# One core, two attention-plus-expert layers: scores contract over 64 rows, two head slots in the two row halves of TensorE

**Trace summary.** One profiled execution on the slowest core, in us unless ns is written; L12 is line 12 of the kernel. 1 busy time (PEld: TensorE's weight loads), 2 busy tenths in 40 slices (PEclk: granted clock), 3 DMA queues, 4 the chain that ended last, 5 costly groups with the idle time before them and its releaser, 6 DMA issues.

```text
span 784.5 us, 10039 instructions
## 1 busy us (share of the span) xinstructions
PE 682.9 (87%) x3461; PEld 492.2 (63%) x3461; DVE 387.4 (49%) x837; ACT 274.4 (35%) x490; POOL 228.9 (29%) x246
## 2 busy tenths in 40 slices
PE   4888886899989999999937897885789999799994
PEld 3546564678856666666625555664568888578883
DVE  7545544573353333333246545528663435953444
ACT  4444453533311111111123453462543333143321
POOL 6003353037301221221242012344361332632310
PEclk9999999999999999999977999997999999999998
DMA  2000048574412212212140000004011121012100
GB/s 75 0 3 4 3 153 330 229 270 150 161 62 41 40 29 42 41 28 42 20 108 0 1 3 3 3 3 161 2 41 40 41 81 66 16 41 80 68 1 27
DMA packets 20880, 49.15 MB, mean 63 GB/s; under 512 B 2401, under 2 KB 13793, under 8 KB 20833
## 3 DMA queue, kind: packets, MB, share of 16 engines
q1 hardware_dynamic: 16752, 43.37, 16.1%
q0 software_dynamic: 4080, 5.15, 3.9%
HBM read 37.82 MB, written 10.43 MB: 62 GB/s over the span
## 4 chain that ended last, share of the span: by engine, by line
PE 75%; DVE 13%; ACT 5%; issue 3%; DMA 2%; POOL 1%; SPq 0%; DVEq 0%; ACTq 0%
PE PB L1270 10%; PE PB L1571 10%; PE PB L1271 10%; PE PB L1272 10%; PE PB L1621 7%; PE PB L1660 5%; PE PB L1579 2%; PE PB L1348 2%; PE PB L1413 2%; PE PB L1392 2%; PE PB L1394 2%; DVE XNP L814 2%; PE PB L1614 2%; PE PB L1369 2%; PE PB L1349 1%
## 5 line engine op out<-in xcount | busy, mean ns | idle before, releaser
L379 POOL TENSOR_TENSOR W1L<-W1R,W1H 128x1024 fp32r<-128x1024 f32 (+1 forms) x28 | 51.8, 1854 | 109.6 <-ACT W1H L517 109.6
L1571 PE MATMUL PB<-WE,XGT 128*128 x184 | 82.9, 593 | 0.5 <-DVE XGT L1076 0.5
L462 POOL DMA_INDIRECT total<-RY,out_row x23 | 36.0, 1566 | 154.3 <-DVE RY L1124 154.3
L608 ACT ACTIVATE P<-PB 128x512 f32<-128x512 f32 x96 | 50.3, 596 | 60.7 <-PE PB L1394 60.6
L409 POOL TENSOR_SCALAR_AFFINE_SELECT P<-P 128x256 f32<-128x256 f32 x64 | 28.0, 441 | 119.4 <-ACT P L608 117.2
L678 ACT ACTIVATE RHT<-PB 128x512 f32<-128x512 f32 x23 | 13.7, 597 | 140.4 <-PE PB L1614 140.4
L1621 PE MATMUL PB<-WE,RHT 128*128 x230 | 55.7, 389 | 0.8 <-ACT RHT L678 0.8
L1212 DVE TENSOR_TENSOR XM<-SK,PB 128x512 f32<-128x512 f32 x28 | 19.2, 686 | 73.8 <-PE PB L1272 42.2
L1571 PEld LDWEIGHTS PB<-WE,XGT 128*128 128x128 f32 x184 | 33.3, 190 | 33.9 <-issue 33.8
L517 ACT ACTIVATE XKh<-XK 128x512 fp32r<-128x512 f32 x42 | 26.5, 632 | 78.2 <-DVE XK L1218 77.0
L1621 PEld LDWEIGHTS PB<-WE,RHT 128*128 128x128 f32 x230 | 41.8, 190 | 12.5 <-issue 7.7
(11 more groups left out here) (272 smaller groups left out, 1744.4 us busy)
## 6 DMA issues: line engine op xcount, KB each, us to landing
WE<-in_we SPq DMA_DIRECT2D x16, 960.0 KB
W1R<-in_w SPq DMA_DIRECT2D x14, 768.0 KB, 4.4
WR<-in_w SPq DMA_DIRECT2D x10, 384.0 KB, 3.5
slots<-empty SPq DMA_DIRECT2D x1, 2990.0 KB, 12.6
XG<-slots SPq DMA_DIRECT2D x23, 130.0 KB, 2.1
X<-in_x SPq DMA_DIRECT2D x4, 256.0 KB, 4.3
total<-X SPq DMA_DIRECT2D x1, 1024.0 KB, 4.7
X<-total SPq DMA_DIRECT2D x4, 256.0 KB, 3.7
```

The source lines that it names most:

```text
L379: g.tensor_tensor(dst, src, f32(hi), ALU.subtract).then_inc(sem(then), 1)
L462: g.indirect_dma_start(out=total0, out_offset=bass.IndirectOffsetOnAxis(ap=out_row[:, i % 4:i % 4 + 1], axis=0), in_=RY[:, i % 2, :], in_o ...
L608: a.activation(dst, src, ACT.Exp, scale=D ** -0.5).then_inc(sem("exp"), 1)
L1571: last = mm(PB[3 * (j % 2) + n][:], XGT[:, j % 2, kt, :], cols_of(ev, kt * WGU + n * 512, 512), start=kt == 0, stop=kt == KT - 1)
```

**Starting point.**

| what | before |
|---|---|
| time, median of 3 (lowest, highest) | 788.79 us (787.02, 788.89) |
| profiled execution: its own time, its span | 786.21 us, 784.5 us |
| mean granted TensorE clock of the span | 0.97 |
| busy in the span: TensorE, VectorE, ScalarE, GpSimd | 682.9, 387.4, 274.4, 228.9 us |
| TensorE weight loads in the span | 492.2 us |
| chain that ended last: TensorE, VectorE, ScalarE | 75%, 13%, 5% of the span |

**Task.**

```python
q = einsum('bse,hed->bhsd', x, Wq) + bq            # 16 heads, 16 features each
k, v = ...                                          # 4 groups, repeated for 4 heads each
scores = einsum('bhqd,bhkd->bhqk', q, k) / sqrt(d)
scores = where(causal, -inf, scores)                # no key behind its query
out = einsum('bhqk,bhkd->bhqd', softmax(scores), v)
x = x + attention(layernorm(x)); x = x + ffn(layernorm(x))   # twice, with other weights
```

**Modification.** Keys are kept once (KS without the slot axis), in both row halves; a slot's scores contract over its own 64 rows, and the products of the two slots are issued alternately, each slot into a bank of its own. Two steps share the units of early and late queries: three units of two banks each per pair of steps, for the maxima and again for the exponentials. The mask of the maxima is added by two products per slot over 64 rows. The keys' second replications are gone (26 replications per layer), and all copies are ScalarE's. Sixteen replications are issued ahead of the loop and ten inside its first four pairs of steps. The ten extra products ahead of the loop are gone. Removed lines that the listing above shows are left out in the last part of the diff.

```diff
-AHEAD = G + 1
...
 REP = [(h, what, n) for h in range(NC)
-       for what, n in [(w, m) for g in range(G) for w, m in (("K0", g), ("K1", g), ("Q", 2 * g), ("Q", 2 * g + 1))]
-       + [("V", 0)]]
-REP_ACT = sum(what != "K1" for _, what, _ in REP)
-REP_DVE = sum(what == "K1" for _, what, _ in REP)
-N_CONST = 6 + E
+       for what, n in [(w, m) for g in range(G) for w, m in (("K", g), ("Q", 2 * g), ("Q", 2 * g + 1))] + [("V", 0)]]
+NREP = len(REP) // NC
+REP_BANKS = (2, 3, 7, 0, 1, 2, 3, 7, 0, 1, 2, 3, 2,
+             3, 2, 3, 2, 3, 2, 3, 3, 3, 2, 2, 2, 3)
+N_SEL = 6
+UNITS = 3 * B * G // 2
+N_CONST = 8 + E
...
-        causal = sb("causal", [128, 4, 128], BF16)
-        ones = sb("ones", [128, 2, 128], F32R)
+        rotated = sb("rotated", [128, 2, 128], BF16)
+        identb = rotated[:, 0, :]
+        causal = sb("causal", [128, 2, 128], BF16)
+        ones = sb("ones", [128, 128], F32R)
+        MX = sb("MX", [128, 2, 2, NH])
-        KS = at(0, "KS", [128, G, 2, T], F32R)
+        KS = at(0, "KS", [128, G, T], F32R)
...
-        SEL = at(80, "SEL", [128, 3 * 2 * G * 128], F32R)
+        SEL = at(80, "SEL", [128, 2 * 2 * G * 128], F32R)
         SELQ = SEL[:, 0:2 * G * 128].rearrange("p (z n c) -> p z n c", z=2, n=G)
-        SELK = SEL[:, 2 * G * 128:].rearrange("p (s z n c) -> p s z n c", s=2, z=2, n=G)
-        stgh = [at(96, "stgh0", [128, 3, C], F32R), at(122, "stgh1", [128, 3, C], F32R)]
-        stgl = [at(102, "stgl0", [128, 3, C], F32R), at(128, "stgl1", [128, 3, C], F32R)]
+        SELK = SEL[:, 2 * G * 128:].rearrange("p (z n c) -> p z n c", z=2, n=G)
+        P1 = at(88, "P1", [128, 2, 2, 4, 128])
+        stgh = [at(96, "stgh0", [128, 3, C], F32R), at(16, "stgh1", [128, 3, C], F32R)]
+        stgl = [at(102, "stgl0", [128, 3, C], F32R), at(22, "stgl1", [128, 3, C], F32R)]
...
             def stacked(l):
                 for i in range(3):
                     qkv_high(l, 0, i)
-                qkv_high(l, 1, 0)
-                replicated(l, 0, 0, 8)
-                qkv_high(l, 1, 1)
-                replicated(l, 0, 8, 12)
-                qkv_high(l, 1, 2)
-                replicated(l, 0, 12, 17)
-                replicated(l, 1, 0, 4)
+                replicated(l, 0, NREP)
+                for i in range(3):
+                    qkv_high(l, 1, i)
                 neg_max(l, 0)
-                replicated(l, 1, 4, 17)
+                replicated(l, NREP, NREP + 3)
...
+                for n in range(B * G // 2):
+                    r = NREP + 3 * (n + 1)
+                    on_all_queries(2 * n)
+                    if r < len(REP):
+                        replicated(l, r, r + 1)
+                    on_late_queries(n)
+                    if n:
+                        values_out(n - 1)
+                    if r + 1 < len(REP):
+                        replicated(l, r + 1, r + 3)
+                    if n % 2 and (n + 1) // 2 < B:
+                        neg_max(l, (n + 1) // 2)
+                    on_all_queries(2 * n + 1)
...
-            def keep_warm(n):
-                for _ in range(n):
-                    mm(PB[7][:], identb[:], causal[:].rearrange("p h k -> p (h k)"), start=True, stop=True)
-            def replicate(l, h, first, last_):
-                for n in range(17 * h + first, 17 * h + last_):
-                    _, what, k = REP[n]
-                    if n >= 2:
-                        by_act, by_dve = rep_taken(n - 1)
-                        pe.wait_ge(sem("rep_act"), REP_ACT * l + by_act)
-                        if by_dve:
-                            pe.wait_ge(sem("rep_dve"), REP_DVE * l + by_dve)
-                    else:
+            def replicate(l, first, last_):
+                for n in range(first, last_):
+                    h, what, k = REP[n]
+                    bank = PB[REP_BANKS[n]]
+                    before = [m for m in range(n) if REP_BANKS[m] == REP_BANKS[n]]
+                    if before:
+                        pe.wait_ge(sem("rep_act"), len(REP) * l + before[-1] + 1)
+                    if n == 0:
                         pe.wait_ge(sem("xt_lo"), 4 * (2 * l) + 4)
-                        pe.wait_ge(sem("sel"), 8 * (l + 1))
-                    bank = PB[2 + n % 2]
+                        pe.wait_ge(sem("sel"), N_SEL * (l + 1))
+                    if n == NREP + 9:
+                        pe.wait_ge(sem("att"), 8 * l + 1)
                     if what == "V":
+                        if h:
+                            pe.wait_ge(sem("att"), 8 * l + 2)
                         pe.wait_ge(sem("kvf"), 2 * l + h + 1)
                         for t in range(4):
                             last = nc.tensor.transpose(bank[:, tsl(t)], KVF[:, h, tsl(t)], ident[:])
                         last.then_inc(sem("rep_mm"), 1)
                         continue
-                    i = 0 if what[0] == "K" else 1 + k // G
+                    i = 0 if what == "K" else 1 + k // G
                     pe.wait_ge(sem("qkv_hi"), 6 * l + 3 * h + i + 1)
                     pe.wait_ge(sem("qkv_lo"), 6 * l + 3 * h + i + 1)
                     m = QKV_ORDER[i]
-                    pick_high = SELQ[:, 0, k % G, :] if what == "Q" else SELK[:, int(what[1]), 0, k, :]
-                    pick_low = SELQ[:, 1, k % G, :] if what == "Q" else SELK[:, int(what[1]), 1, k, :]
-                    mm(bank[:], pick_high, stgh[h][:, m, :], start=True, stop=False)
-                    mm(bank[:], pick_low, stgl[h][:, m, :], start=False, stop=True).then_inc(sem("rep_mm"), 1)
+                    sel = SELQ if what == "Q" else SELK
+                    mm(bank[:], sel[:, 0, k % G, :], stgh[h][:, m, :], start=True, stop=False)
+                    mm(bank[:], sel[:, 1, k % G, :], stgl[h][:, m, :], start=False, stop=True).then_inc(sem("rep_mm"), 1)
             def attention(l):
...
+                rows_of = (slice(0, 64), slice(64, 128))
+                def built(st):
+                    pe.wait_ge(sem("rep_act"), len(REP) * l + NREP * (st // (2 * G)) + 3 * (st % G) + 3)
+                def banks_for_max(unit):
+                    return [PB[A_BANKS[(2 * unit + slot) % 3]] for slot in range(2)]
+                def max_taken(unit, slot):
+                    if unit >= 2 or (unit == 1 and slot):
+                        pe.wait_ge(sem("max"), 48 * l + 2 * unit + slot - 2)
+                def scores_late(st):
+                    unit, b, g = 3 * (st // 2) + st % 2, st // G, st % G
+                    q, banks = b * S + 128, banks_for_max(unit)
+                    built(st)
+                    if unit % 6 == 1 and unit > 6:
+                        pe.wait_ge(sem("nm_lo"), 4 * l + unit // 6)
+                    for j in range(2):
+                        for slot, r in enumerate(rows_of):
+                            if j == 0:
+                                max_taken(unit, slot)
+                            mm(banks[slot][:, j * S:(j + 1) * S], QS[r, 2 * g + j, q:q + 128], KS[r, g, b * S:(b + 1) * S],
+                               start=(j == 0), stop=False)
+                    for c in range(2):
+                        for slot, r in enumerate(rows_of):
+                            last = mm(banks[slot][:].rearrange("p (j k) -> p j k", j=2)[:, :, 128:256], rotated[r, c, :],
+                                      causal[r, c, :].unsqueeze(1).broadcast_to([64, 2, 128]), start=False, stop=(c == 1))
+                            if c:
+                                last.then_inc(sem(f"a_mm{slot}"), 1)
+                def scores_early(n):
+                    unit, b = 3 * n + 2, n // 2
+                    q, banks = b * S, banks_for_max(unit)
+                    for i in range(4):
+                        g, j = 2 * (n % 2) + i // 2, i % 2
+                        for slot, r in enumerate(rows_of):
+                            if i == 0:
+                                max_taken(unit, slot)
+                            mm(banks[slot][:, tsl(i)], QS[r, 2 * g + j, q:q + 128], KS[r, g, q:q + 128],
+                               start=(i == 0), stop=False)
+                    for c in range(2):
+                        for slot, r in enumerate(rows_of):
+                            last = mm(banks[slot][:].rearrange("p (j k) -> p j k", j=4), rotated[r, c, :],
+                                      causal[r, c, :].unsqueeze(1).broadcast_to([64, 4, 128]), start=False, stop=(c == 1))
+                            if c:
+                                last.then_inc(sem(f"a_mm{slot}"), 1)
                 def transposed_max(b):
...
+                    pe.wait_ge(sem("max"), 48 * l + 12 * (b + 1))
                     for qt in range(2):
...
+                        last = nc.tensor.transpose(PB[A_BANKS[2]][0:16, tsl(qt)], MX[:, b % 2, qt, :], ident[:])
                     last.then_inc(sem("max_T"), 1)
...
+                def banks_for_exp(unit):
+                    return [PB[B_BANKS[(2 * unit + slot) % 3]] for slot in range(2)]
```

(168 more changed lines are left out.)

163 lines of the change are left out of this document (34 added, 129 removed).

**Effect.** Run time went down by 4.0%.

The changed kernel takes 756.21 us (median of 4, 753.97 to 759.42) against 787.9 us of the kernel before (median of 4): a ratio of 0.9603, with a 95% interval of 0.9565 to 0.9640. Its profiled execution took 753.97 us with a span of 752.2 us.

The account below looks back on a forecast made before the run. TensorE was taken to bound both changed stretches. 12 us per layer ahead of an even loop gives 24 us for two layers, plus a few for replications hidden in waits: 757 us, between 738 and 778.

Parts of the forecast that it names:

- Ahead of the loop it forecast 12 us less per layer: Stacked-layout stretch before the step loop: 18 fewer replications at 0.70 us are 12.6 us, taken as 12 us per layer.
- The ten extra products were priced at 2.2 us: Ahead of the loop: dropping ten 512-column warm-up matmuls, about 2.2 us at 0.24 us for a second matmul.
- replications hidden in waits: Whole kernel: a few us of gain added to the 24 us for two layers, for replications hidden in waits.
- The loop would come out even: Step loop: pairs gain 3.5 us and batch ends perhaps 2, against about 5 for ten replications inside.
- gain of the row halves: Step loop: two steps fall from 7.34 to 6.9 us with halves side by side; eight pairs gain 3.5 us.
- ten replications inside: Step loop: ten replications moved into it cost about 5 us.
- Two steps without replications would take 6.9 us: Step loop: about 4.2 us of scores and weight loads, 2.1 of transposes and value products, some 0.6 of new waits.
- The gain at batch ends: Step loop: shorter waits at batch ends gain perhaps 2 us.
- The strongest way to slower: Step loop: row halves do not overlap, it loses 14 to 16 us per layer, ending near 795; slower overall 0.08.

**Why the prediction was right in time, and where its steps were off.**

The prediction was 757 us (738 to 778); the time is 756.2. The main cause of the gain is the shorter part ahead of each loop, where the layout is built: 45.43 to 29.59 us and 46.51 to 29.42 us, 32.9 us in all, while the loops come out even (62.36 to 62.71 us, 62.08 to 63.08). A replication is two products with a selection matrix into a PSUM bank and the copy out; 34 of them per layer stood ahead of the loop, now 16 do. Taken off one after the other, the kernel before took 785.3 us without its ten extra products (0.9964 of its time in the same rounds), 767.6 us when also the eight second key replications were left out (the second slot then reads the first slot's keys), the changed kernel took 766.2 us with all 26 replications ahead of the loop, and 756.2 us with ten of them inside.

- **Ahead of the loop it forecast 12 us less per layer, from 18 replications at 0.70 us.** The mechanism was right, the size too small: 15.8 and 17.1 us. The term that was mis-sized is the price of a replication. Leaving out the eight second key replications, beyond the ten extra products, saved 6.1 and 8.6 us ahead of the two loops, 0.76 and 1.07 us for each; building all 26 ahead in the changed kernel cost 0.93 and 1.06 us for each of the ten. Why this is more than the distance between two starts on the chain, no run shows; in the second layer the granted clock rose with it (0.96 to 0.98). The ten extra products were priced at 2.2 us (ten times 0.24 us is 2.4) but are not seen in the 12; leaving them out took 1.5 us off each part ahead. The prediction made up for all this with some 8 us that it added for replications hidden in waits. No row stood behind that addition, and the runs do not bear out its reason: the ten inside the loop cost what was forecast. That the sum met the time within 1 us is luck; the range did not need it.
- **The loop would come out even: gain of the row halves against the cost of ten replications inside.** Both totals were right. With all replications ahead, the loop takes 57.6 and 57.7 us against 62.3 and 62.1 in the kernel before with one key copy: 4.7 and 4.5 us, where 5.5 was forecast. In the first loop TensorE's busy time fell by 7.3 us and its idle time rose by 2.6, where the forecast's terms add up to 8.3 (eight pairs, 7.34 less 6.3 us each) and 2.8 (eight times 0.6, less 2 at batch ends). The ten replications inside cost 5.1 and 5.4 us, where 5 was forecast, and part of that is a lower granted clock (0.97 and 0.95 against 1.00). That they cost 9.3 and 10.6 us ahead of the loop was not seen: the move by itself is worth 10 us. Inside the idle time two misses cancel, as the next two items show.
- **Two steps without replications would take 6.9 us: 6.3 of TensorE and 0.6 of new waits.** TensorE's work was right, the waits were not, and such a pair got slower instead of faster. A pair before and a pair after:

```profile
75.50:82.84 7.34, 7.34 (x69) 5.20 (x68) 4.89 (x9) 3.75 (x7) 2.90 (x7) 1.00 0.01 2
78.23:85.84 7.61, 6.32 (x81) 4.12 (x80) 4.84 (x9) 3.75 (x7) 2.87 (x7) 1.00 0.02 4
```

  The columns are the stretch, its us, then the busy us of TensorE, of its weight loads, of VectorE, ScalarE and GpSimd, and the granted clock. Before, TensorE had no idle time; now 1.29 us are idle, as 0.70 us of a reduction of VectorE and 0.61 us of an exponential of ScalarE stand on the chain. Both engines have work for well under the pair (4.84 and 3.75 us busy), as forecast; it is not their throughput but the round trip, since a unit (one group of products of both slots) takes two of three PSUM banks and so needs a bank that the unit before has just filled. With the maxima read over half the columns the first loop was 1.4 us shorter and its waits for a reduction fell from 3.6 to 2.3 us; the kernel took 748.0 us, in part by a higher granted clock in the second loop (1.00 against 0.95).
- **The gain at batch ends, where a batch's maxima are transposed and negated, was put at 2 us per layer.** It is larger, and it makes up for these waits. The waits of the first loop before and after (waited for: us in total, times, longest):

```profile
PE PB L1377 <- DVE MX L857: 3.8, 3, 1.3
PE PB L1363 <- DVE nml L865: 3.0, 2, 1.5
PE PB L1392 <- DMA NEGM<-nml: 1.1, 1, 1.1
```

```profile
PE PB L1413 <- DVE MX L872: 3.6, 5, 0.7
PE PB L1459 <- ACT P L611: 2.3, 4, 0.6
PE PB L1444 <- DMA NEGM<-nml: 1.5, 1, 1.5
```

The waits for the batch's last maxima before their transposes (3.8 us) and for the low part of the negated maxima (3.0 us) are gone, and 5.9 us of waits within the pairs stand in their place.

- **The strongest way to slower: the halves do not overlap, 795 us.** It did not happen, and it was the right condition to name: with the same products over all 128 rows, none able to run beside another, the kernel took 784.6 us, at a granted clock of 1.00 in the loops as before the change. The price in the loops was put too high (14 to 16 us per layer; 10.9 and 10.2 measured), and 3.0 and 4.4 us in the parts ahead were not named. The overlap does not by itself make the kernel much faster: with 26 replications ahead in both, the changed kernel took 766.2 us and the kernel before, with one key copy for both slots, 767.6. It pays for 18% more score columns (13,300 against 11,300 in two steps), and lets one key copy serve both slots.

Two products of 512 columns in the two row halves took 0.24 us on the chain (84.24 to 84.47), as long as one over 128 rows before. The Trainium skill's page "TensorE: Matmul & The Clock Gate" (Part 3, "The mechanism") states that products in different row groups overlap; the trace agrees. By the starts in the trace the halves do not keep one common order: with the products of a unit issued slot by slot, a later product of the first half started at 81.28 us, earlier ones of the second half at 81.30. The same section of the Trainium skill's page states that products start and end strictly in program order; here the starts differ, and the measurement decides.

**What to carry to other kernels.**

Look for work that a new arrangement makes unnecessary before counting faster instructions: here leaving out the second copy of the keys was worth 17.7 us, the largest single step, and the products side by side were what paid for doing without it. Work that must stay can cost half as much when it is moved from a stretch of serial hand-offs into a loop with idle time: here ten replications per layer, 10 us in all. And when TensorE's work in a loop shrinks, price the bank hand-offs one by one: a wait of one reduction and one exponential per pair of steps does not show in the busy shares, and here such waits came to 5.9 us in the first loop.

**What the runs showed of the hardware.**

- TensorE's clock can sit near its lower level while the engine is busy nearly all the time. With both slots' products in rows 0 to 63, the loops were granted 0.51 and 0.52 (the lower of the clock's two levels, 1.2 of 2.4 GHz, nearly throughout) at 97% busy and the kernel took 905.8 us; with the same products over 128 rows the loops were granted 1.00, and with the two halves side by side 0.97 and 0.95.
- In the changed kernel the clock also dipped after a stretch in which TensorE stood idle for part of the time, among it the wait of 1.5 us for the negated maxima. Busy time by stretch, and below it the value products on the chain in the dip and behind it:

```profile
90.00:95.00 5.00, 3.48 (x46) 1.75 (x46) 2.80 (x8) 2.89 (x6) 2.38 (x5) 1.00 0.22 73
95.00:100.30 5.30, 4.73 (x34) 2.41 (x32) 0.49 (x5) 3.52 (x7) 3.29 (x7) 0.68 1.07 345
100.30:105.00 4.70, 4.02 (x49) 2.03 (x48) 1.11 (x3) 3.15 (x7) 2.61 (x6) 1.00 1.07 320
```

```profile
96.95 0.99 PE PB L1478 x8
...
100.50 0.56 PE PB L1478 x8
```

  The loops before the change had 1.00, with waits as long (1.5 us). With all replications ahead of the loop the same wait of 1.5 us came too, TensorE was busy for 3.80 of the 5 us before 100 us, and the clock stayed at 1.00 behind it. So the idle time alone does not tell when the clock falls, and what made it fall here stays open.
- The two row halves do not keep step with each other: issued slot by slot, products of both halves still ran side by side, one half already in the next unit, and the kernel lost only 4 us (760.3). In the changed kernel too a product of the next unit (L1444, at 45.54 us) started ahead of the last one of the unit before (L1417, at 45.62 us).
